# Field squares by ScalarE in place of a half-height VectorE product, and wide rows turned by one field

## The diff under test

The `wide` rows are read one field further on, so that the four tiles of layer 0 hold the field differences 1 to 16. The pairs that this counts twice (those 16 apart, from the upper half of the fields) get weight zero. What is then missing are the squares of the fields: ScalarE makes them from `base` with one 128 x 512 activation, right behind the copy of `base` to ps_x0, and TensorE takes them as the fifth tile, 128 partitions high, with weights that are zero but on one partition in four. VectorE's z_last product goes.

```diff
-def is_last(layer, part, g):
+def is_square(layer, part, g):
     return layer == 0 and g == 1
-DVE_PRODUCTS = [x for x in PRODUCTS if not on_pool(*x)]
-Z_PRODUCTS = [x for x in DVE_PRODUCTS if not is_last(*x)]
+DVE_PRODUCTS = [x for x in PRODUCTS if not on_pool(*x) and not is_square(*x)]
...
-        z_last = sb("z_last", [K, PW])
+        z_square = sb("z_square", [P, PW])
...
             def load_base(part):
                 sp.wait_ge(rows_parked[part], 16)
                 if part >= 2:
-                    sp.wait_ge(z_vector, vector_done(0, part - 2))
                     sp.wait_ge(x0_ready, part - 1)
+                    sp.wait_ge(square_ready, part - 1)
...
-                                 bass.AP(rows.tensor, (part * 2 * F + 4 * g) * PW, [[PW, F], [4 * PW, 4], [1, 4 * PW]])
+                                 bass.AP(rows.tensor, (part * 2 * F + 4 * g + 1) * PW, [[PW, F], [4 * PW, 4], [1, 4 * PW]])
...
-                    if is_last(*product):
-                        if part > 0:
-                            dve.wait_ge(z_used, consumed((layer, part - 1, g)))
-                        nc.vector.tensor_tensor(z_last[:], ps_x0[0:K], base[part % 2][K:P], ALU.mult
-                                                ).then_inc(z_vector, 1)
-                        continue
...
                     if g == 0 and layer == 0:
                         dve.wait_ge(x0_ready, part + 1)
-                        dve.wait_ge(base_in[part % 2], 16 * (part // 2 + 1))
...
                 nc.scalar.activation(ps_x0[:], base[part % 2][:], ACT.Copy).then_inc(x0_ready, 1)
+                if part > 0:
+                    act.wait_ge(z_used, consumed((0, part - 1, 1)))
+                nc.scalar.activation(z_square[:], base[part % 2][:], ACT.Square).then_inc(square_ready, 1)
...
+                    elif is_square(*product):
+                        pe.wait_ge(square_ready, part + 1)
...
-                        if is_last(*product):
-                            weights, moving = w0[0:K, t], z_last
+                        weights = w12[:, layer - 1, t] if layer else w0[:, t]
+                        if is_square(*product):
+                            moving = z_square
...
-    i, field = p // 4, (p // 4 + 4 * (p % 4) + t) % F
+    i, field = p // 4, (p // 4 + 4 * (p % 4) + t + 1) % F
...
-    mirror[0::4, 0] = 0
-    low = np.arange(F // 2)
-    pairs[0:K:4, 4], mirror[0:K:4, 4] = w[low, low + F // 2], w[low + F // 2, low]
+    pairs[K + 3::4, 3] = mirror[K + 3::4, 3] = 0
+    pairs[0::4, 4] = w[np.arange(F), np.arange(F)]
```

More of the change, by code:

```diff
@@ L150, in build @@
         z_pool = sem("z_pool")
+        square_ready = sem("square_ready")
         z_used = sem("z_used")
@@ L271, in _ @@
                     product = (layer, part, g)
-                    if on_pool(*product):
+                    if on_pool(*product) or is_square(*product):
                         continue
-                    if is_last(*product):
-                        if part > 0:
-                            dve.wait_ge(z_used, consumed((layer, part - 1, g)))
-                        nc.vector.tensor_tensor(z_last[:], ps_x0[0:K], base[part % 2][K:P], ALU.mult
-                                                ).then_inc(z_vector, 1)
-                        continue
-                    n = Z_PRODUCTS.index(product)
+                    n = DVE_PRODUCTS.index(product)
                     if n >= ZSLOTS:
-                        dve.wait_ge(z_used, consumed(Z_PRODUCTS[n - ZSLOTS]))
+                        dve.wait_ge(z_used, consumed(DVE_PRODUCTS[n - ZSLOTS]))
                     if g == 0 and layer == 0:
                         dve.wait_ge(x0_ready, part + 1)
-                        dve.wait_ge(base_in[part % 2], 16 * (part // 2 + 1))
                     elif g == 0 and layer == 1:
@@ L447, in _ @@
                     for t in range(a, b):
-                        if is_last(*product):
-                            weights, moving = w0[0:K, t], z_last
+                        weights = w12[:, layer - 1, t] if layer else w0[:, t]
+                        if is_square(*product):
+                            moving = z_square
                         else:
-                            weights = w12[:, layer - 1, t] if layer else w0[:, t]
                             moving = z_own[:, POOL_PRODUCTS.index(product) % OWN_SLOTS, t - a] \
-                                if on_pool(*product) else z[:, Z_PRODUCTS.index(product) % ZSLOTS, t - a]
+                                if on_pool(*product) else z[:, DVE_PRODUCTS.index(product) % ZSLOTS, t - a]
                         for c in range(2):
```

## The computation

```python
e = stack([tbl_f[ids[:, f]] for f in range(32)], axis=1)   # [512, 32, 16]
x0 = xk = e
for W in (W0, W1, W2):                                     # 32x32x64, then 32x64x64
    xk = relu(einsum('bmd,bhd,mhk->bkd', x0, xk, W))
    outs.append(sum(xk, axis=2))
h = concatenate(outs + [dense_ctx], axis=1)
h = maximum(h @ W_top1 + b_top1, 0); h = maximum(h @ W_top2 + b_top2, 0)
y = h @ W_top3
```

## Baseline

| | |
|---|---|
| median of 3 runs | 342.55 us (342.34 to 345.59) |
| profiled execution, its own time | 346.23 us |
| its span in the profile | 344.4 us |
| PE busy | 300.5 us, 87% |
| DVE busy | 276.8 us, 80% |
| POOL busy | 273.0 us, 79% |
| ACT busy | 149.4 us, 43% |

### Its profile

The page is one execution under the profiler, slowest core; times in us unless marked ns, Lnnn a source line. Parts: engine busy times, 40 slices in busy tenths (PEclk is TensorE's granted clock), DMA queues, the critical chain, the costliest instruction groups (busy, mean ns, idle before and its releaser), DMA issues. The chain is left out here.

```text
span 344.4 us, 6369 instructions
## 1 busy us (share of the span) xinstructions
PE 300.5 (87%) x2600; PEld 190.0 (55%) x2600; DVE 276.8 (80%) x160; ACT 149.4 (43%) x397; POOL 273.0 (79%) x166
## 2 busy tenths in 40 slices
PE   0058788899999999999999999999999999999985
PEld 0034455555555556666565666655555566656654
DVE  0015657999999999799999999799999965798800
ACT  1004272618181818336363637172727364261402
POOL 4777879898989987896889877958899995949900
PEclk9999999999999999999999999999999999999995
DMA  7487959695968584929394868658684902910000
GB/s 203 103 291 257 369 192 380 200 407 193 395 208 347 192 349 144 405 62 386 125 360 165 294 253 285 257 207 321 213 327 152 361 31 74 390 75 1 2 0 0
DMA packets 21807, 77.30 MB, mean 224 GB/s; under 512 B 4145, under 2 KB 11185, under 8 KB 13458
## 3 DMA queue, kind: packets, MB, share of 16 engines
q1 hardware_dynamic: 16018, 73.47, 55.1%
q0 software_dynamic: 4096, 1.06, 3.6%
q10 hardware_dynamic: 1664, 2.36, 2.5%
HBM read 74.78 MB, written 2.10 MB: 223 GB/s over the span
## 5 line engine op out<-in xcount | busy, mean ns | idle before, releaser
L292 DVE TENSOR_TENSOR z<-ps_x,wide 128x2048 f32<-128x2048 f32 x111 | 248.4, 2280 | 38.3 <-DMA wide<-x_rows 26.7
L455 PE MATMUL ps_y<-z,w 128*64 128x256 f32 x1776 | 207.0, 382 | 14.8 <-DVE z L292 14.1
L455 PEld LDWEIGHTS ps_y<-z,w 128*64 128x64 f32 x1776 | 124.0, 137 | 90.7 <-DVE z L292 24.5
L236 POOL TENSOR_TENSOR z_own<-x_copy,wide 128x2048 f32<-128x2048 f32 x33 | 150.5, 4566 | 15.8 <-PE ps_y L455 9.0
L221 POOL DMA_INDIRECT x<-in_tables_dram,idx x128 | 121.9, 952 | 35.3 <-issue 34.6
L324 ACT ACTIVATE ps_x<-ps_y 64x256 f32<-64x256 f32 x128 | 45.7, 357 | 109.7 <-PE ps_y L455 107.1
L455 PE MATMUL ps_y<-z_own,w 128*64 128x256 f32 x528 | 62.1, 379 | 0.0
L324 ACT ACTIVATE x_copy<-ps_y 64x256 f32<-64x256 f32 x128 | 48.4, 378 | 3.1
L455 PEld LDWEIGHTS ps_y<-z_own,w 128*64 128x64 f32 x528 | 37.9, 137 | 19.1
L324 ACT ACTIVATE x<-ps_y 64x256 f32<-64x256 f32 x32 | 12.1, 379 | 45.6 <-PE ps_y L455 45.2
L418 PE MATMUL ps_mlp<-w 128*64 128x256 f32 x88 | 11.5, 418 | 21.4 <-ACT ps_x L320 21.4
(11 more groups left out here) (14 smaller groups left out, 27.2 us busy)
## 6 DMA issues: line engine op xcount, KB each, us to landing
wide<-x_rows SPq DMA_DIRECT2D x64, 1024.0 KB, 9.0
base<-x_rows SPq DMA_DIRECT2D x16, 256.0 KB, 3.0
x<-in_tables_dram,idx POOLq DMA_INDIRECT x128, 4.4
x_rows<-x SPq DMA_DIRECT2D x16, 128.0 KB, 1.8
w<-in_w_dram ACTq DMA_DIRECT2D x1, 1024.0 KB, 7.9
top<-in_W_top_dram ACTq DMA_DIRECT2D x1, 512.0 KB, 8.5
top1a<-in_W_top_dram ACTq DMA_DIRECT2D x1, 256.0 KB, 7.4
w<-in_w_pairs_dram ACTq DMA_DIRECT2D x1, 160.0 KB, 2.7
```

The costliest lines, as they stand in the source:

```text
L236: nc.gpsimd.tensor_tensor(z_own[:, n % OWN_SLOTS], one[:].unsqueeze(1).broadcast_to([P, 4, PW]), wide[part % WIDE_SLOTS][:, 4 * g:4 * g + ...
L292: nc.vector.tensor_tensor(z[:, n % ZSLOTS], one.unsqueeze(1).broadcast_to([P, 4, PW]), wide[part % WIDE_SLOTS][:, a:b, :], ALU.mult).then_ ...
L455: mm = nc.tensor.matmul(ps_y[K * c:K * c + K, bank, 0:HALF], weights, moving[:, c * HALF:(c + 1) * HALF], start=t == 0, stop=t == total - 1)
```

## Forecast, written ahead of the run

VectorE sets the pace in the body, until it waits for ScalarE's relu into ps_x1. About ten regular rounds x 0.35 = 3.5 us, plus perhaps 0.8, take 4.3 us off 342.55: 338.3 us, range 335.0 to 341.5.

## On the chip

New time over old: 0.9937, so faster.

| | before | after |
|---|---|---|
| median of 19 runs | 343.43 us | 341.19 us |
| lowest and highest | 341.45, 346.73 | 340.27, 342.61 |
| profiled execution, its own time | 346.23 us | 340.27 us |
| its span | 344.4 us | 338.5 us |

The ratio is 0.9937, 95% interval 0.9913 to 0.996: 2.2 us less, where 4.3 us were forecast. The kernel after stands 2.9 us above the forecast 338.3 us; 0.9 of that is the kernel before itself, whose median was 342.55 us in the three runs that the forecast started from and 343.43 in these nineteen.

The account below looks back on a forecast made before the run.

Parts of the forecast that it names:

- ten regular rounds x 0.35 = 3.5 us: Sum over regular rounds: about ten rounds, each some 0.35 us shorter, give 3.5 us of the 4.3 us forecast.
- That VectorE sets the pace, and that the gain ends at ScalarE: Body: VectorE is busy 39.88 of 40 us; after 0.39 us of slack it waits for ScalarE's relu into ps_x1.
- What the slack is worth per round: VectorE's layer 1 start at 174.91 against ps_x1 ready at 174.52: 0.39 us slack, some 0.35 with the handover.
- What z_last cost VectorE: VectorE, each of 16 rounds: the z_last product takes 0.68 us, about 0.70 us with its gap.
- How many rounds have it: Whole kernel: about ten regular rounds were said to gain 0.35 us each.
- The rounds with MLP work: TensorE is closer to its limit there; these and the late rounds gain perhaps 0.8 us together.
- The start and the end: No term for the first round; the late rounds share perhaps 0.8 us with the MLP rounds.
- The rival, that the square or a switch of functions holds up ScalarE's relus: ScalarE outlasts its 6.36 us gap; each round 0.2 us longer, 345.5 us; slower by over 1% had chance 0.04.

## Looking back

### Why the forecast had the way right and the size wrong

The main cause: the change took 0.83 us per round off VectorE, the engine that had no idle time in a regular round, and then ScalarE's order of relus became the limit. A regular round (from one of VectorE's reductions of `both` to the next, without MLP work) went from 17.40 to 17.16 us and not to 16.57, because VectorE now waits 0.51 us for ScalarE's relu into ps_x1. With that relu moved 0.78 us forward, ahead of the one into `both`, and the gathers of 13 of the 16 parts left out, most regular rounds took 16.57 us (with the gathers kept, one took 17.68, in which TensorE waited 0.93 us for GpSimd's product); with the z_last product put back on VectorE, into a tile that nothing reads, they took 17.40 again and the kernel 343.05 us, against 341.19 with the change and 343.43 before.

The step that failed is the sum: "ten regular rounds x 0.35 = 3.5 us". There are seven such rounds, and they gave 1.3 us together, by the profiled rounds of the kernel with z_last's product put back and of the kernel after. All other rounds, for which the forecast had 0.8 us, gave 1.7, nearly all of it in the first and the last round, where it was not looked for: so luck made up part of the miss.

**That VectorE sets the pace, and that the gain ends at ScalarE: right.** The forecast read from the times of one round that ps_x1 was ready shortly before VectorE wanted it (0.39 us, it said), and that only so much could be taken. The trace after shows just that wait. Moving the relu in the kernel before the change left its regular rounds at 17.40 us, so the limit came only with the change.

**What the slack is worth per round: mis-sized.** "Some 0.35 with the handover" was 0.24. The forecast had VectorE's fourth product start at 174.91 us, by a quarter of the block's 8.88 us for each product. But products in a block overlap a little: they start 2.20 us apart and last 2.28. A window of the timeline of before that holds the fourth alone shows its start:

```profile
174.86 2.28 DVE L292 TENSOR_TENSOR z<-ps_x,wide 128x2048 f32<-128x2048 f32 x1
```

ScalarE's relu into ps_x1 ended at 174.52. So the slack was 174.86 - 174.52 = 0.34 us and not 0.39. The handover from ScalarE to VectorE took 0.08 us, where the forecast left some 0.04 for it. 0.34 - 0.08 = 0.26, near the 0.24 that a round gained.

**What z_last cost VectorE: too small, without effect on the sum.** The forecast had 0.70 us; it was 0.83 (17.40 - 16.57). The slack was the smaller of the two either way.

**How many rounds have it: mis-counted.** The sum took ten regular rounds, with one round read; there are seven, six of which gained 0.24 us and one lost 0.14. In that one, right behind the second pair, the view has VectorE wait 0.88 us for TensorE; it was not taken apart. The term of 3.5 us measured 1.3.

**The rounds with MLP work: the wrong engine.** They were said to gain little because TensorE is close to its limit. In the body they come as two pairs, which gain nothing (39.15 us before, 39.35 and 39.03 after), and what holds those is ScalarE's order. The two late rounds ahead of the last one, with MLP work too, took 18.33 and 20.71 us in both kernels. The round in which VectorE has a fourth product of layer 2 gains the full 0.83 us (19.60 to 18.77), and the one behind it gives it back (19.55 to 20.58 and 20.26). The timeline of before, around the MLP work:

```profile
135.06 2.05 PE L405 MATMUL ps_mlp<-hid,top 128*128 128x128 f32 x16 [0.74 <-ACT hid L336]
...
145.03 0.68 DVE L265 TENSOR_REDUCE pooled<-x 64x32 f32<-64x512 f32 x1 [2.06 <-ACT x L324]
```

and of after:

```profile
126.43 1.49 PEld L453 LDWEIGHTS ps_y<-z_own,w 128*64 128x64 f32 x16 [0.55 <-POOL z_own L236]
...
131.56 0.78 ACT L320 ACTIVATE both<-ps_y 64x256 f32<-64x256 f32 x2
132.37 1.14 ACT L332 ACTIVATE hid<-ps_mlp,bias 128x128 f32<-128x128 f32 x4
...
133.56 2.05 PE L401 MATMUL ps_mlp<-hid,top 128*128 128x128 f32 x16 [0.88 <-ACT hid L332]
...
143.53 0.68 DVE L265 TENSOR_REDUCE pooled<-x 64x32 f32<-64x512 f32 x1 [3.21 <-ACT x L320]
```

TensorE stands still for ScalarE's hid, which has to wait behind the relu into both, and VectorE then waits for x: 3.21 us in place of 2.06. TensorE is part of that chain, with no other pause between hid and x; but later in the second round VectorE waits 0.63 us for ps_x1 too, as in a regular round, and both waits go with ScalarE's order (0.89 + 0.63 = 1.52 us in the second pair). With the relu into both moved, such a pair fell from 39.03 to 37.52 us in the changed kernel (the second pair; with the gathers cut too, 37.53 in both pairs), and from 39.15 to 38.35 in the one before. In the first pair GpSimd has a part in it: TensorE's weight load stands still for 0.55 us until z_own is there (first row), and without the gathers that pair takes 39.06 us in place of 39.35.

**The start and the end: larger than thought.** The first full round gained 0.91 us and the last 0.79, against the kernel with the product put back, where the forecast had "perhaps 0.8 us" for these and the MLP rounds together; why they gained so much was not taken apart.

**The rival, that the square or a switch of functions holds up ScalarE's relus: it did not happen, as its low chance said.** The square takes 0.61 us and leaves ScalarE a pause of 6.13. The Trainium skill (ScalarE: Activation LUTs, What ACT_TABLE_LOAD costs) gives about 2.66 us in total for a switch to another set of functions. The trace has no such gap: the square at 177.87 starts 0.54 us after the copy at 177.33, and ScalarE then waits 6.14 us for TensorE.

### What to carry to other kernels

When work leaves the engine that sets the pace, follow the round to the next wait with its time in hand: here the operand that had been ready 0.34 us early allowed a gain of 0.24 of the 0.83 us. Read the start of an operation from the trace and don't divide a block's time by its operations, since they overlap. Then count the rounds of each kind over the whole timeline before multiplying, since a round that VectorE sets may stand ahead of one that takes the gain back. A second edit can be worth more after the first one than alone: the relu's move left the regular rounds of the kernel before at 17.40 us, and in the changed kernel took the first of them from 17.16 to 16.57.

### What the runs showed of the hardware that was not expected

- A VectorE product of 0.68 us cost 0.83 us of a round, since it also broke a block of products in two. Those in a block start every 2.20 us, while each takes 2.28. The Trainium skill (Vector Engine (DVE) Microarchitecture Reference, Measured stream behaviour on trn2) gives 1.0417 ns per column and about 75 ns per instruction after overlap; by that estimate 2048 columns take 2.21 us in a block, and the trace, with 2.20, agrees.
- TensorE's four matmul instructions on the fifth tile took 0.57 us from the first start to that of the next group with 64 partitions (29.02 to 29.59), and 0.43 with 128 (29.00 to 29.43):

```profile
29.02 0.65 PE L455 MATMUL ps_y<-z_last,w 64*64 64x256 f32 x4
...
29.59 3.24 PE L418 MATMUL ps_mlp<-w 128*64 128x256 f32 x28
```

```profile
29.00 0.60 PE L453 MATMUL ps_y<-z_square,w 128*64 128x256 f32 x4
...
29.43 3.19 PE L414 MATMUL ps_mlp<-w 128*64 128x256 f32 x28
```

  The first fence is the timeline of before, the second that of after. With the product put back the 128-partition tile stayed and the rounds were at 17.40 us all the same, so this 0.14 us was not on the path there.
- TensorE's granted clock at the end of the kernel fell to 0.50 in some profiled executions (before, relu moved, gathers cut) and not in others; the same sixteen MLP matmuls took 3.78 us and 2.05 us. With the relu moved it fell in the body as well, to 0.50 from 295 to 300 us, after TensorE had stood still for 3.22 us. A difference between two spans has to be cleared of it first.
